# Attention: the probabilities-times-V group ahead of the transposes

## What was changed

In each unit of TensorE's program, the block with the probabilities-times-V group, which runs in every fourth unit, now stands between the scores and the transposes. The waits go with their blocks, and the other engines' programs are as they were.

```diff
                         nc.tensor.matmul(ps_scores[n % 2][:, :], stack[:, h, 0, cols(r)], stack[:, h, 1, :],
                                          start=True, stop=True).then_inc(scores_mm, 1)
-                    u = n - T_LAG
-                    if (u >= 0 and cur) or (u < 0 and prev):
-                        pe.wait_ge(exp_done, b * UN + u + 1)
-                        if u >= 2 or prev:
-                            if by_dve(u - 2):
-                                pe.wait_ge(pt_by_dve, b * DVE_MOVES + dve_moved(u - 2))
-                            else:
-                                pe.wait_ge(pt_by_act, b * ACT_MOVES + act_moved(u - 2))
-                        for k in range(R):
-                            last = nc.tensor.transpose(ps_probs_t[u % 2][:, cols(k)],
-                                                       probs[:, u % 4, cols(k)], ident[:, :])
-                        last.then_inc(pt_mm, 1)
                     if n % HG == HG - 1:
                         g = (n - PV_LAG) // HG
                         if (g >= 0 and cur) or (g == -1 and prev):
...
                             last.then_inc(pv_mm, 1)
+                    u = n - T_LAG
+                    if (u >= 0 and cur) or (u < 0 and prev):
+                        pe.wait_ge(exp_done, b * UN + u + 1)
+                        if u >= 2 or prev:
+                            if by_dve(u - 2):
+                                pe.wait_ge(pt_by_dve, b * DVE_MOVES + dve_moved(u - 2))
+                            else:
+                                pe.wait_ge(pt_by_act, b * ACT_MOVES + act_moved(u - 2))
+                        for k in range(R):
+                            last = nc.tensor.transpose(ps_probs_t[u % 2][:, cols(k)],
+                                                       probs[:, u % 4, cols(k)], ident[:, :])
+                        last.then_inc(pt_mm, 1)
                     for t in (1, 2):
                         if cur and n in QK_STEPS[t]:
```

## What the kernel has to compute

```python
h = jnp.maximum(_layernorm(x, axis=-1), 0.0)
q = _split_heads(h @ Wq + bq); k = _split_heads(h @ Wk + bk); v = _split_heads(h @ Wv + bv)
scores = jnp.einsum('bhqd,bhkd->bhqk', q, k) / jnp.sqrt(HD)
scores = scores + beta * adj[:, None]
scores = jnp.where(adj[:, None] > 0, scores, -9e15)
probs = jax.nn.softmax(scores, axis=-1)
x = x + merge_heads(jnp.einsum('bhqk,bhkd->bhqd', probs, v))
```

## Where the time went without the edit

| | |
|---|---|
| time, median of 3 runs | 2475.33 us (2474.21 to 2476.99) |
| time of the profiled execution | 2475.91 us |
| its span | 2474.2 us |
| TensorE matmuls busy | 2372.0 us, 96% |
| VectorE busy | 1819.1 us, 74% |
| ScalarE busy | 1422.4 us, 57% |
| GpSimd busy | 1054.9 us, 43% |
| exp on ScalarE, 768 times | 553.0 us, 721 ns each |
| copies of transposes on ScalarE, 592 times | 351.1 us, 593 ns each |

### One profiled run, no edit

The page is one execution under the profiler, slowest core; times in us unless marked ns, Lnnn a source line. Parts: engine busy times, 40 slices in busy tenths (PEclk is TensorE's granted clock), DMA queues, the critical chain, the costliest instruction groups (busy, mean ns, idle before and its releaser), DMA issues.

```text
span 2474.2 us, 59971 instructions
## 1 busy us (share of the span) xinstructions
PE 2372.0 (96%) x19446; PEld 2147.6 (87%) x19446; DVE 1819.1 (74%) x4487; ACT 1422.4 (57%) x3190; POOL 1054.9 (43%) x1085
## 2 busy tenths in 40 slices
PE   6999999999999999997999999999999999999997
PEld 5888888888888888875899999999999999999897
DVE  5777777777777777765768778677687786877866
ACT  4888888888888888876433332333333333333232
POOL 2223332123223332120357556465574654746646
PEclk9999999999999999998999999999999999999999
DMA  5456555555566556544201011010020100201000
GB/s 156 113 145 159 147 137 145 146 127 123 136 152 158 141 137 152 144 92 115 94 18 46 24 41 45 17 43 26 17 68 6 54 26 17 68 0 60 27 1 27
DMA packets 123599, 207.15 MB, mean 84 GB/s; under 512 B 18416, under 2 KB 63984, under 8 KB 123376
## 3 DMA queue, kind: packets, MB, share of 16 engines
q1 hardware_dynamic: 123376, 204.28, 31.3%
HBM read 78.39 MB, written 25.17 MB: 42 GB/s over the span
## 4 chain that ended last, share of the span: by engine, by line
PE 31%; POOL 10%; issue 7%; DVE 4%; ACT 1%; POOLq 0%; DVEq 0%; ACTq 0%
PE b_ps_rows L989 14%; PE b_ps_mixed L1022 9%; PE b_ps_u L976 5%; POOL b_rows L901 2%; POOL z_or_y L893 2%; POOL z_or_y L895 2%; DVE b_z L1157 2%; PE b_ps_t L962 1%; PE b_ps_t L1006 1%; POOL b_at_diag L879 1%; POOL b_rstd_m L886 1%; POOL b_rstd_x L857 1%; PE b_ps_u L981 0%; ACT b_h_hi L1069 0%; DVE b_mixed L1228 0%
## 5 line engine op out<-in xcount | busy, mean ns | idle before, releaser
L501 ACT ACTIVATE a_probs<-a_probs,a_neg_max 128x512 f32<-128x512 f32 x768 | 553.0, 721 | 78.3 <-DVE a_neg_max L615 75.3
L379 PE MATMUL a_ps_probs_t<-a_ident,a_probs 128*128 128x128 f32 x3072 | 463.5, 273 | 4.2 <-ACT a_probs_t L494 1.8
L379 PEld LDWEIGHTS a_ps_probs_t<-a_ident,a_probs 128*128 128x128 f32 x3072 | 380.7, 141 | 82.6 <-DVE a_probs_t L624 5.8
L989 PE MATMUL b_ps_rows<-b_w_hi,b_h_lo 128*128 128x384 f32 x1152 | 403.2, 350 | 6.5 <-DVE b_full L1210 6.4
L494 ACT ACTIVATE a_probs_t<-a_ps_probs_t 128x512 f32<-128x512 f32 x592 | 351.1, 593 | 86.1 <-PE a_ps_probs_t L379 81.5
L989 PE MATMUL b_ps_rows<-b_w_hi,b_h_hi 128*128 128x384 f32 x1152 | 387.6, 336 | 0.0
L989 PE MATMUL b_ps_rows<-b_w_lo,b_h_hi 128*128 128x384 f32 x1152 | 387.5, 336 | 0.0
L901 POOL TENSOR_TENSOR b_rows<-b_full,b_rows 128x384 fp32r<-128x384 f32 x256 | 270.1, 1055 | 264.8 <-ACT b_rows L1093 263.4
L368 PE MATMUL a_ps_scores<-a_stack 128*128 128x512 f32 x768 | 341.2, 444 | 16.2 <-DMA a_stack<-a_qk_src 14.3
L615 DVE CUSTOM_DVE_ANT_0 a_probs<-a_ps_scores,a_neg_adj_odd 128x512 f32<-128x512 f32 x384 | 261.4, 686 | 125.1 <-PE a_ps_scores L368 114.8
L615 DVE CUSTOM_DVE_ANT_0 a_probs<-a_ps_scores,neg_adj_or_x 128x512 f32<-128x512 f32 x384 | 262.2, 686 | 109.5 <-PE a_ps_scores L368 104.5
(11 more groups left out here) (140 smaller groups left out, 4881.0 us busy)
## 6 DMA issues: line engine op xcount, KB each, us to landing
a_stack<-a_qk_src SPq DMA_DIRECT2D x768, 128.0 KB, 2.6
adj_or_delta<-in_adj_dram SPq DMA_DIRECT2D x16, 1024.0 KB, 8.5
x_or_own<-in_x_dram SPq DMA_DIRECT2D x16, 768.0 KB, 4.6
a_x_res<-in_x_dram SPq DMA_DIRECT2D x16, 768.0 KB, 4.8
x_dram<-a_x SPq DMA_DIRECT2D x64, 192.0 KB, 2.1
out_dram<-z_or_y SPq DMA_DIRECT2D x64, 192.0 KB, 2.2
b_adj_even<-in_adj_dram SPq DMA_DIRECT2D x8, 1024.0 KB, 5.2
b_adj_odd<-in_adj_dram SPq DMA_DIRECT2D x8, 1024.0 KB, 7.1
```

The source lines that it names most:

```text
L379: last = nc.tensor.transpose(ps_probs_t[u % 2][:, cols(k)], probs[:, u % 4, cols(k)], ident[:, :])
L501: act.activation(probs[:, n % 4, :], probs[:, n % 4, :], ACT.Exp, scale=-1.0, bias=neg_max[:, n:n + 1], accum_out=row_sum[:, par, r, h:h + ...
L989: last = nc.tensor.matmul(ps_rows[k % 2][:, 0:D], h_part[a][:, c, cols(r)], w_part[b][:, l, m, c, :], start=(c == 0 and n == 0), stop=(c = ...
```

## Expected

The prediction took TensorE to bound the attention phase, with no instruction removed. A new copy wait of 19 us plus 16 us from idle ScalarE made 35 us more, 2510 us, 8 times in 10 between 2476 and 2548.

## On the chip

Run time went up by 2.2%.

With the change the kernel takes 2530.8 us (median of 4 runs, 2527.54 to 2532.14) against 2474.77 us before on the same chip: 1.0225 times the time, 95% interval 1.0207 to 1.0243, or 56 us more. The profiled execution has a span of 2529.0 us against 2474.2 us.

A forecast was written before the change was run, and what follows sets the result against it.

The forecast's parts named there:

- The first term: Ahead of P in attention: a new wait for the last copy P needs, 0.1 us mean over 192 groups, 19 us.
- the second term: ScalarE idles while T ends about a microsecond later, then catches up before the next P; 16 us in all.
- The strongest way to the other side: Idle gap ahead of P absent behind scores, copies in time: 0.17 us less in 192 groups, 2443 us; faster (over 0.2%) 0.12.

## Looking back

### Why the prediction held the time but came out low

The kernel became slower because P, the probabilities-times-V group, now meets the end of a copy that is still running. Before, the four transposes T stood between the scores and P and covered that time. Now TensorE is idle ahead of P for 61.0 us in place of 4.9, and the transposes, which could have run, wait behind. The kernel took 2530.8 us against 2474.77. With two of the four transposes put back ahead of P it took 2495.26 us; with P run one unit later, so that its copies are done, and still ahead of the transposes, it took 2475.41 us.

- That TensorE bounds the attention and that moving a block saves no work: held. The durations stayed, units without P nearly kept their length (1.242 and 1.247 us), and all but about 2 us of the growth of the profiled execution lies in the stretch from the first to the last P.
- The first term, a new wait for the last copy of 0.1 us in the mean of 192 groups, 19 us: mis-sized, and this is the step that failed. Measured, the idle time ahead of P rose from 0.03 to 0.32 us for each group (4.9 and 61.0 us over 192), a part of it by copies that end later, which is the second term. The 0.1 us was taken from two units, one with a wait of 0.15 us and one with none (units 27 and 31 of a graph). In the timeline of the kernel before, the last copy ends 0.52 us after the start of the scores in the mean, and anywhere from 0.20 us (unit 31, one of the two) to 0.90 us (unit 35), while P could start 0.41 us after them (its mean in the kernel with P one unit later, where the copies are done). Nor were the groups looked at whose last copy is VectorE's, in units 15, 35 and 39: it ends 0.56, 0.90 and 0.77 us after the scores, and the idle time ahead of P went from 0.00, 0.14 and 0.01 to 0.23, 0.56 and 0.46 us there. As an estimate, from each group's copy end with 0.06 to 0.09 us added and never under 0.405 us, P would have started 0.62 to 0.64 us after the scores even had the copies ended as before. That is 0.20 to 0.22 us sooner than its 0.84 us with T ahead. T on top behind P is worth 0.37 us (the 0.26 us by which the unit grew and the 0.11 us by which P did start sooner). What the wait adds is the 0.37 us less the 0.20 to 0.22 us, some 0.16 us for each group, about 31 us in place of 19.
- The second term, 16 us as ScalarE is idle while T is late and then has to catch up: near in size, though not measured alone, and in part by luck, as its place was forecast wrongly. The last copies end 0.11 us later after the scores (0.64 against 0.52 us), and P started at 0.73 us in place of the 0.62 to 0.64 us of the estimate, about 0.1 us for each group, 17 to 20 us. It was expected in groups with no projection to fill TensorE, put at four of twelve; in seven of twelve units with P (11, 15, 27, 35, 39, 43 and 47 of a graph) no other work of TensorE stands behind P. The copies are later in units 19, 23, 31 and 47 (by 0.29, 0.32, 0.40 and 0.51 us) and earlier in unit 3 (by 0.18 us), and of the four the first three have such work behind them. And the lateness counts only because P waits for it: with P one unit later the late transposes left ScalarE idle ahead of its copies 43 us longer than in the same kernel with P behind them (102.1 against 58.8 us), and the time was 8.2 us shorter.
- The sum of 35 us against 56 measured: both terms together come to about 50 us by these estimates, and the other units bring 3 us more (576 times 0.005 us).
- The strongest way to the other side, that the gap ahead of P would go away behind the scores and the kernel take 2443 us (0.17 us less in 192 groups, 33 us): it did not come, first of all because the copies were not in time. With P one unit later, and so with copies in time, P ahead of the transposes was 8.2 us faster than P behind them (2475.41 against 2483.61 us), a quarter of the 33. Part of the gap stays: behind scores that follow transposes P starts 0.41 us after the scores, and transposes in the same place start 0.32 us after them (medians of that kernel), which leaves some 0.09 us.

### What to carry to other kernels

Before two blocks of an in-order engine are swapped, ask of each which input arrives last and how long before its use it is ready: the block whose input is oldest belongs in front, since it covers the wait of the other. A row of waits near zero does not say that there is slack; here it was near zero because the transposes covered it, and the slack is read as the spread over all groups of the time from the producer's end to the consumer's start, not from two of them. If the order has to be turned round, shift the consumer by one step as well: here that brought back the whole loss.

### What the runs showed of the hardware

TensorE's weight loads pause on both sides of P, even where P waits for no copy. In all orders tried the instruction behind P starts about 1.01 us after P's start, with 0.20 us of idle time ahead of its weight load. Ahead of P's first weight load TensorE's weight loads stand idle for 0.17 us behind transposes and 0.25 us behind scores (medians of the two kernels with P one unit later), while ahead of the weight load of transposes behind scores the median is zero. P is made of matmuls with 32 columns of weights (128*32 in the rows), all else in the unit of matmuls with 128. The Trainium skill, "TensorEngine Tiling (Array Packing)", section "Key Properties", says that a change of the tiling mode drains TensorE. The trace agrees with that as far as the gaps stand at just these changes, 0.17 to 0.25 us ahead of P and 0.20 us behind it; no run here changed the tiling alone.

A wait can also be booked under "issue". In the unit shown of the changed kernel P starts 0.13 us after the end of the copy that it needs; its matmul is put down to the copy with 0.64 us, and its weight load to "issue" with 0.95 us. The idle time of the matmuls (61.0 us) was the better measure of the wait than a sum by releaser.
